# Norms, gate products and top-two choices of node tiles 0 to 3 ahead of tile 4's attention; row copies fetched in expert block 3; score tables loaded bucket by bucket

### Which function is being tuned?

```python
# layer 0, graph part (GATv2, 4 heads): softmax of edge scores over each destination's edges
agg = segment_sum(alpha[:, :, None] * xl[src], dst)
h   = elu(agg + bias) + xn
x   = x + layernorm(h) * gamma + beta + mix(xn)
# layer 0, experts: the top two of 16, 512 hidden columns
z      = layernorm(x)
logits = z @ gate_w + gate_b
w, e   = top_k(softmax(logits), 2);  w = w / sum(w)
x      = x + sum_j w_j * ((silu(z @ w1[e_j]) * (z @ w2[e_j])) @ w3[e_j])
```

### What does the change do?

Four things. TensorE's turning and gate products of tiles 0 to 3 become `turn_late(0)`, called before the probabilities of tile 4 are turned. VectorE's norms of tiles 0 to 3, the copy of their turned rows and their top-two choices move between `add_elu(3)` and `merge_piece(T - 1)`, with ScalarE's copy to match. In both expert stages the slot numbers and weights are written out in block 1 instead of 3, and read back to all partitions in block 3 instead of block 20 (layer 0) or 12 (layer 1). SyncE waits for each bucket before loading its piece of tables 0 to 3, where it waited once for each destination tile.

```diff
-ENDS = [T * m for m in range(1, T)] + [T * (T - 1) + s for s in range(1, T)]
+ENDS = list(range(1, BUCKETS))
...
+            def turn_late(c):
+                off, w, tiles = LATE[c]
+                pe.wait_ge(sem("xn"), T + tiles[-1] + 1)
+                for k in range(K2):
+                    bank, done = group(("xnT1", k, c))
+                    for t in tiles:
+                        mm = pe.transpose(...)
+                    mm.then_inc(done, 1)
+                for k in range(K2):
+                    read_out(pe, "xnT1", k, c)
+                for t in tiles:
+                    bank, done = group(("gate0", t))
+                    for k in range(K2):
+                        mm = pe.matmul(bank[0:P, 0:NE0], fa[:, k, t * P:(t + 1) * P], W("gate0", k), ...)
+                    mm.then_inc(done, 1)
...
                     for i in range(0, len(steps), H):
+                        if i == len(steps) - H:
+                            turn_late(0)
                         turn(i)
...
-            for c, (off, w, tiles) in enumerate(LATE):
-                ...  (the same body, for both parts)
+            turn_late(1)
...
             last_maxima(0)
             add_elu(3)
+            add_normed(0, 1, 2, 3)
+            norm_again(0, 1, 2, 3)
+            late_from_fm(0)
+            for t in range(T - 1):
+                top_two("gate0", NE0, vec[0:P, V_GATEB:V_GATEB + NE0], t)
             merge_piece(T - 1)
             last_maxima(1)
-            add_normed(0, 1, 2, 3)
             average(T - 1)
-            norm_again(0, 1, 2, 3)
             add_elu(T - 1)
             add_normed(T - 1)
             norm_again(T - 1)
-            late_from_fm(0)
+            late_from_fm(1)
...
-                for t in range(T):
-                    if ahead is not None and t == T - 2:
-                        ahead()
-                    ...  (logits, max, max_index)
+                for t in tiles:
+                    top_two(gate_name, ne, bias, t)
...
             shift_logits, shares = route("e0", "gate0", NE0, NBLK0, vec[0:P, V_GATEB:V_GATEB + NE0], 0.0,
-                                         lambda: late_from_fm(1))
+                                         (T - 1,))
...
                         if m == T - 1:
                             elu_exponentials(m - 1)
+                            late_from_fm(0)
                         exponentials(m * H)
...
-                    if static and b == 4 + (nblk - 8) // 4 * 4:
+                    if static and b == 3:
                         fetch_info()
...
-                    if static and b == 3:
+                    if static and b == 1:
                         act.wait_ge(sem(name + "_routed"), 4)
                         act.dma_start(slot_rows[0]..., slotf...)
                         act.dma_start(slot_rows[1]..., wtop...)
...
                 for s in range(T):
+                    await_scatters(m * T + s)
                     load_piece(m, s)
...
-            await_scatters(0)
             load_table(0)
             sp.wait_ge(sem("h2"), 2)
-            await_scatters(1)
             load_table(1)
             sp.wait_ge(sem("h2"), 3)
-            await_scatters(2)
             load_table(2)
-            await_scatters(3)
             load_table(3)
             sp.wait_ge(sem("merged"), 3)
             for s in range(T - 1):
-                await_scatters(T - 1 + s)
+                await_scatters(T * (T - 1) + s)
                 load_piece(T - 1, s)
```

More of the change, by code:

```diff
@@ L788, in _ @@
             pe.wait_ge(sem("z_read"), SORTED)
+            def turn_late(c):
[4 more added lines that the diff above has]
+                    for t in tiles:
+                        mm = pe.transpose(bank[:, t * P - off:t * P - off + P], xn[:, t, k * 128:(k + 1) * 128],
+                                          ident[0:P, 0:P])
+                    mm.then_inc(done, 1)
[4 more added lines that the diff above has]
+                    for k in range(K2):
+                        mm = pe.matmul(bank[0:P, 0:NE0], fa[:, k, t * P:(t + 1) * P], W("gate0", k),
+                                       start=(k == 0), stop=(k == K2 - 1))
+                    mm.then_inc(done, 1)
             def attend(name, scores, v_rows, tiles_of):
@@ L1566, in norm_again, with top_two @@
                         .then_inc(sem("xn"), 1)
+            def top_two(gate_name, ne, bias, t):
+                bank, freed = got(dve, (gate_name, t))
+                if bias is None:
+                    ins = v.tensor_scalar(lg[:, t, 0:ne], bank[0:P, 0:ne], rstd[:, t:t + 1], None, ALU.mult)
+                else:
+                    ins = v.tensor_tensor(lg[:, t, 0:ne], bank[0:P, 0:ne], bias, ALU.add)
+                ins.then_inc(freed, 1)
+                read_out(dve, gate_name, t)
+                own.link(v.max(top8[:, t, :], lg[:, t, 0:ne]))
+                own.note(v.max_index(topi[:, t, :], top8[:, t, :], lg[:, t, 0:ne]))
             def late_from_fm(c):
@@ L1595, in _, with route @@
             norm_again(T - 1)
-            late_from_fm(0)
+            late_from_fm(1)
             read_out(dve, "l0", "agg")
             dve.wait_ge(sem("xn"), 2 * T)
-            def route(name, gate_name, ne, nblk, bias, eps, ahead=None):
-                for t in range(T):
-                    if ahead is not None and t == T - 2:
-                        ahead()
[L1606 to L1614, removed]
+            def route(name, gate_name, ne, nblk, bias, eps, tiles=range(T)):
+                for t in tiles:
+                    top_two(gate_name, ne, bias, t)
                 own.fence()
@@ L2216, in experts, with late_from_fm @@
                 block_steps(act, nblk, step)
+            def late_from_fm(c):
+                off, w, _ = LATE[c]
+                bank, freed = got(act, ("xnT1", 0, c))
+                a.activation(fa[:, 0, off:off + w], bank[:, 0:w], ACT.Copy).then_inc(freed, 1)
             act.wait_ge(sem("counted"), SORTED)
@@ L2221, in _ @@
             attend("l0", all_tiles)
-            for c, (off, w, _) in enumerate(LATE):
-                bank, freed = got(act, ("xnT1", 0, c))
-                a.activation(fa[:, 0, off:off + w], bank[:, 0:w], ACT.Copy).then_inc(freed, 1)
+            late_from_fm(1)
             shares("gate0", NE0)
```

### Where does the old version spend its time?

How to read it: one execution, slowest core, us unless ns; L and a number is a source line. 1 busy time by engine, 2 the same in 40 slices (tenths; PEclk the granted TensorE clock), 3 DMA queues, 4 the chain that set the end, 5 groups by cost and what they waited for, 6 DMA issues and landing times.

```text
span 1044.0 us, 18395 instructions
## 1 busy us (share of the span) xinstructions
PE 844.3 (81%) x5485; PEld 735.6 (70%) x5485; DVE 779.3 (75%) x2013; ACT 353.1 (34%) x1004; POOL 391.1 (37%) x321
## 2 busy tenths in 40 slices
PE   4898877898599986834499998868993894999996
PEld 2578766777588875834399998745892683899885
DVE  7779898778866688968778885776888648766635
ACT  0277544444364356622111111013540361211110
POOL 3279477767667566850222221500000001221105
PEclk9998997979699998966599999878996997999999
DMA  8740000000311444410389999710000002888873
GB/s 289 245 169 2 2 4 2 3 3 3 82 21 5 97 98 98 73 21 7 121 308 318 314 325 339 252 60 0 2 1 1 0 2 86 309 299 305 296 294 101
DMA packets 44439, 129.36 MB, mean 124 GB/s; under 512 B 14045, under 2 KB 28339, under 8 KB 37323
## 3 DMA queue, kind: packets, MB, share of 16 engines
q1 hardware_dynamic: 27902, 112.64, 33.0%
q0 software_dynamic: 10464, 8.67, 4.7%
q10 hardware_dynamic: 5992, 7.04, 1.9%
HBM read 108.83 MB, written 19.26 MB: 123 GB/s over the span
## 4 chain that ended last, share of the span: by engine, by line
PE 50%; DVE 19%; DMA 13%; POOL 8%; issue 7%; ACT 1%; DVEq 0%; POOLq 0%; SPq 0%; ACTq 0%
PE bank L880 13%; DMA pair_scores<-arena,pair_cells 7%; POOL pair_scores L2314 6%; PE bank L891 6%; PE bank L668 5%; PE bank L600 4%; PE bank L813 4%; POOL arena L2348 2%; DMA arena<-in_exp 2%; PE bank L802 2%; DMA arena<-slot_y,sloti 2%; PE bank L978 2%; DVE tc L1302 2%; PE bank L534 1%; PE bank L646 1%
## 5 line engine op out<-in xcount | busy, mean ns | idle before, releaser
L2314 POOL DMA_INDIRECT pair_scores<-arena,pair_cells x184 | 242.1, 1316 | 117.5 <-issue 55.1
L2338 POOL DMA_INDIRECT arena<-row_tab,ids x42 | 57.7, 1375 | 436.9 <-DVE ids L1724 429.9
L880 PE MATMUL bank<-arena 128*128 128x128 f32 x1480 | 181.3, 281 | 2.8 <-DMA arena<-in_exp 2.7
L880 PEld LDWEIGHTS bank<-arena 128*128 128x128 f32 x1480 | 175.5, 197 | 5.2 <-DMA arena<-in_exp 4.3
L668 PE MATMUL bank<-x_hi,hot 125*125 x368 | 120.5, 351 | 6.9 <-issue 0.7
L2071 ACT ACTIVATE tc<-bank 125x256 f32<-125x256 f32 x184 | 70.5, 384 | 136.3 <-PE bank L668 124.7
L668 PE MATMUL bank<-x_lo,hot 125*125 x368 | 107.1, 310 | 0.0
L891 PE MATMUL bank<-arena 128*128 128x256 f32 (+1 forms) x404 | 97.4, 384 | 0.5 <-issue 0.5
L668 PEld LDWEIGHTS bank<-x_hi,hot 125*125 125x125 f32 x368 | 77.2, 210 | 20.8 <-issue 18.3
L1302 DVE TENSOR_TENSOR tc<-tc,vec 125x512 f32<-125x512 f32 x92 | 63.7, 692 | 33.4 <-ACT tc L2072 33.0
L891 PEld LDWEIGHTS bank<-arena 128*128 128x128 f32 (+1 forms) x404 | 72.1, 190 | 14.2 <-issue 6.8
(11 more groups left out here) (410 smaller groups left out, 1684.6 us busy)
## 6 DMA issues: line engine op xcount, KB each, us to landing
arena<-in_exp SPq DMA_DIRECT2D x25, 1024.0 KB, 7.1
arena<-in_exp SPq DMA_DIRECT2D x17, 1386.0 KB, 6.3
arena<-in_exp0o SPq DMA_DIRECT2D x25, 512.0 KB, 7.3
pair_scores<-cnt SPq DMA_DIRECT2D x10, 1093.8 KB
arena<-in_exp1o SPq DMA_DIRECT2D x17, 640.0 KB
arena<-pair_scores SPq DMA_DIRECT2D x25, 218.8 KB
slot_y<-arena ACTq DMA_DIRECT2D x34, 128.0 KB, 6.5
fmaps<-pair_scores SPq DMA_DIRECT2D x15, 218.8 KB
```

The costliest lines, as they stand in the source:

```text
L880: mm = pe.matmul(banks[1 + 2 * q + buf][0:rows, i * SLOTS:(i + 1) * SLOTS], w_in(s, q, k, m, rows), xsT[:, s, k, :], start=(k == 0), stop= ...
L2314: p.indirect_dma_start(out=pair_scores[which], in_=sc_ring[:, i, which, :], in_offset=None, out_offset=bass.IndirectOffsetOnAxis(ap=pair_c ...
L2338: p.indirect_dma_start(out=xs[:, q, :], out_offset=None, in_=tab, in_offset=bass.IndirectOffsetOnAxis(ap=ids[:, q, :], axis=0))\
```

### What were the times without the change?

| | us or share |
|---|---|
| median of 3 runs | 1051.82 |
| the profiled execution: time / span in the profile | 1045.91 / 1044.0 |
| TensorE / VectorE / ScalarE / GpSimd busy | 81% / 75% / 34% / 37% |
| chain that ended last: PE, DVE, DMA, POOL, issue | 50%, 19%, 13%, 8%, 7% |
| last pair of score slots done on VectorE / last piece of the last table merged from | 410.7 / 471.46 |
| top two of all five tiles done, layer 0 | 503.7 |
| layer 0's expert blocks, 519 to 640 us: DMA busy share, GB/s | 0.94, 319 |
| the last return gather of layer 0: issued / landed | 668.56 / 682.58 |
| weight load of one layer-0 expert: 1024 KB / 512 KB, from issue to landing | 7.1 / 7.3 |

### Did it help?

The edit hardly moved the run time (-0.49%).

The kernel after takes 1045.72 us (median of 20 runs, 1041.03 to 1049.85); measured beside it, the kernel before takes 1049.99 us (median of 20 runs, 1043.74 to 1056.1). The ratio is 0.9951, 95% interval 0.9934 to 0.9968: faster by 4 to 5 us.

The account below looks back on a forecast made before the run. VectorE was taken to bound the kernel around the last tile's attention. Terms of 0 for attention and -7.2 + 3 for the experts, about -4.5 us, gave 1047.3 us, range 1041.5 to 1053.5.

Parts of the forecast that it names:

- 0, -7.2 and +3: Predicted change in us: 0 for attention; for layer 0's experts, -7.2 for VectorE's row-copy wait and +3 for weight-stream cost.
- The inserted work overflows the gap by 8 us: VectorE before the last table piece's merge: some 19 us of early-tile work fills a 10.79 us idle, overflowing about 8 us.
- The work behind tile 4's average shrinks by as much: Behind tile 4's average, second norm, copy, products and top two of the early tiles go, about 8 us.
- So the two cancel and the attention is worth nothing: Layer 0's attention: overflow and saving cancel, all top twos done near 503.7 us as before, 0 gain.
- Loading the tables bucket by bucket changes nothing by itself: Table loads: tables and scatters may come forward, but nothing waited for them except the VectorE gap, now closed.
- The wait for the row copy goes, 7.2 us: Layer 0's experts: VectorE's 7.2 us wait for the 12.36 us row copy, which delays the last gathers, disappears.
- Two to four microseconds come back in the weight stream: Layer 0's experts: the early 1.28 MB copy returns 2 to 4 us as TensorE weight waits or delayed stores.
- About 4.2 us are left in layer 0's experts: Layer 0's expert stage: net of -7.2 + 3, which the prediction rounded to about -4.5 us.
- No change in layer 1's experts: Layer 1's expert stage: the copy already came two blocks ahead with no such wait, so no change.

### Why was the prediction right, and which step was too sure?

The forecast was 1047.3 us, 4.5 us less than before (its terms, 0, -7.2 and +3, add to -4.2). Measured were 1045.72 us and a ratio of 0.9951 (0.9934 to 0.9968). The gain has two causes. The slot numbers and weights that layer 0's last blocks need on all partitions, the row copy, are fetched early, so VectorE's 7.2 us wait for them is gone and the expert stage is 3 to 4 us shorter. And the norms and top twos of tiles 0 to 3 fill the time in which VectorE waited for the scatters, so a late end of the scatters no longer delays the attention. With the row copy put back to its old blocks the kernel still gained (ratio 0.9957, 0.9933 to 0.9982); with the row copy moved alone it gained as much (0.9957, 0.9924 to 0.999). The intervals are too wide to say which is larger. The two gains would add to 0.9%, and the whole change measured 0.5%; whether they overlap or this is the width of the intervals is open. So the forecast of the time came out in part by luck: it gave the attention nothing, which alone with the loading by bucket gained 0.4%.

Another thing differs between these kernels. In the 26 runs of the kernel before on that chip the mean granted clock of TensorE was 0.889, in the 12 with the row copy put back 0.892 and in the 12 with it moved alone 0.893. Runs with a lower granted clock were longer, so this may hold a part of the gain, and no run separates it.

**The inserted work overflows the gap by 8 us: right.** Norms, turning, products and top two of tiles 0 to 3 were put at 19 us, against VectorE's wait of 10.8 us for the last table piece. The kernel after spends 18.7 us there, and the merge of the last piece moves from 471.46 to 478.57 us.

**The work behind tile 4's average shrinks by as much: right within a microsecond.** From the merge of the last piece to the end of the top two the old order took 32.3 us in the first trace, 31.4 with the copies moved alone and 31.4 with the last scatters left out; the new order takes 24.0 to 24.8 us in five traces. That is 7 to 8 us less. The first norm's 7.4 us indeed saved almost nothing there: from the merge to tile 4's average it is 11.2 us instead of 11.9, and VectorE now stands 3.6 us for ScalarE and 4.2 us for TensorE in that stretch. Leaving the first norm behind the merge was not tried.

**So the two cancel and the attention is worth nothing: here the prediction was too sure.** It took the 10.8 us gap of one trace for a constant. The gap ends when the last scatter has landed, and that moves: with the attention order of the kernel before, the last piece was issued at 466.7 us in one execution and at 473.7 in another, and its merge began at 471.5 and 478.5. In the old order most of it goes to the end, 6.2 of 7.1 us: the top two ended at 503.7 and 509.95 us. In the new order VectorE reaches the merge at 478.6 to 480.9 us whatever the scatters do: the last piece was issued anywhere from 466.6 to 470.3 us in four such traces, and even at 444.2 us in a fifth, and the top two ended at 502.6 to 505.7 us in all. So the attention part gains by as much as the old order's merge would start after a break-even near 472 us (an estimate: the new order's 502.6 to 505.7 us less the 31.4 to 32.3 us of the old give 470 to 474), which is a last piece issued near 467 us, 4.8 us earlier. That came to 1.1 us in the profiled pair, and about 6 us between the execution with the late scatters and the kernel with the copies put back, both on one chip. Leaving out scatters shows both sides. Without the 12 last scatters the old order ends the top two at 491.9 us and the new one at 504.0, and the new one is 6 us slower as a whole (1043.84 against 1037.59 us), although it keeps the better place of the copy. That the median execution of the kernel before has a gap longer than 10.8 us fits these runs, but only two traces of the old order with all scatters exist, and they are the two named here.

**Loading the tables bucket by bucket changes nothing by itself: in line with the traces, not tried alone.** VectorE never waited for tables 0 to 3 in either kernel: its merges follow one another without a gap from 410.8 us, and they start within 0.1 us of each other. The kernel with the row copy put back kept this loading, so its gain cannot be split between the two; whether the loading moves the scatters' end is open.

**The wait for the row copy goes, 7.2 us: right.** VectorE stood 7.15 us for it in block 20 before, 8.65 us with the copies put back, and not at all after. GpSimd's last gather of block rows came 6.8 us earlier (645.29 instead of 652.05 us), but the return gathers started only 4.2 us earlier, since the last store of block outputs now landed 2.9 us after GpSimd was ready for them.

**Two to four microseconds come back in the weight stream: right for this pair, at the low end of the range over all traces.** From block 1 to block 8 TensorE takes 42.3 us where it took 39.8; four traces with the early copy take 41.2 to 43.0 us, three with the late copy 39.8 to 40.2, and with the fetches cut to 16 numbers it takes 40.3. So most of the 1 to 3 us hangs on the transfer. In each of the four the step from block 4 to 5, right behind the fetch, is 1 to 3 us too long, with TensorE waiting for weights. By block 20 some has been regained: it starts 0.6 us after the kernel before's (635.17 and 634.59 us), from 1.0 us ahead at block 1.

**About 4.2 us are left in layer 0's experts: slightly too much, 3.0 measured in the first pair.** All traces with the late copy take 187.2 to 188.7 us from the top two to layer 1's norm, all with the early copy and nothing else changed there 183.6 to 185.05, so 3 to 4 us is its worth. What the prediction had not seen is the next limit. The last return gather is issued 4.5 us earlier (668.56 to 664.03 us), but layer 1's weights, 2.2 and 1.7 MB, are now issued 8.9 us earlier (667.47 to 658.60 us), 5.4 us ahead of it instead of 1.1. The median gather takes 9.7 us to land where it took 5.1 (8.7 us with the row copy moved alone, where the loads again went 5.5 us ahead), and VectorE's wait for the gathers grows from 2.3 to 6.1 us. With these loads held until the gathers had landed, the median gather took 5.9 us, VectorE's wait for them was gone and the stage shrank by another 4.7 us, to 180.4 (1044.69 us as a whole, ratio 0.9908). The Trainium skill (DMA: Bandwidth & Descriptors, section Queues, rings and completion order) states that each DMA engine takes turns between the queue rows it has work for, a packet at a time. The runs are in line with it, in that gathers from GpSimd's queue slow down when SyncE's loads are in flight (9.7 against 5.9 us); the taking of turns itself they do not show.

**No change in layer 1's experts: right.** The last wait for its gathers is 3.4 us after and 3.5 us before, and from its top two to the end both kernels take 168.6 us.

### What carries over to other kernels?

Before filling an idle stretch that ends with a long chain of DMAs, look at its end in several executions: one trace gives one draw of it (10.8 and 16.8 us here), and work moved into such a gap can pay in the executions where it is longer, even where the sum of one trace says zero. The same work becomes pure loss once the chain ahead is shortened, so shorten the chain first; here leaving out twelve scatters that carried no edge with this input was worth 1.1% in the old order (ratio 0.989), while the new order with the same cut measured 0.9976 (0.9943 to 1.001), no better than without it. A small transfer that someone needs late should be issued early, but a transfer nobody needs yet should not run beside the one that ends the stage: holding it took 4.7 us off this stage, of which 1.3 us were left by the next stage's top two, in one trace.

### What did the runs show of the hardware?

The end of 184 dependent indirect scatters, with the same input and the same order of scatters, was spread over 7 us (last piece issued at 466.7 and 473.7 us in two traces of the old order, 466.6 to 470.3 in four of the new). The time of the kernel before ranged from 1043.7 to 1056.1 us in 20 runs, that of the kernel after from 1041.0 to 1049.9. The narrower range fits an order that no longer passes the scatters' end on, but that was not shown run by run. A part of the spread goes with the granted clock: in the 20 runs of the kernel after it lay between 0.885 and 0.897, and the runs with the lower values were the longer ones (correlation with the span -0.69).

A write-out of 4.9 KB of slot weights from 125 partitions took 8.0 us to land inside the weight stream, more than the median 6.9 us of a 1 MB weight load beside it; in two other traces ScalarE could go on 6.1 and 6.4 us after its issue. Ten return gathers of 125 rows took a median of 9.7 us beside 3.9 MB of loads, 5.1 us where these were issued 1.1 us before the last gather, and 5.9 us where they waited for all gathers.
